# The gather's row one-hots on GpSimd in eight pieces instead of one VectorE instruction

**Profile.** How to read it: one execution, slowest core, us unless ns; L and a number is a source line. 1 busy time by engine, 2 the same in 40 slices (tenths; PEclk the granted TensorE clock), 3 DMA queues, 4 the chain that set the end, 5 groups by cost and what they waited for, 6 DMA issues and landing times.

```text
span 451.3 us, 12461 instructions
## 1 busy us (share of the span) xinstructions
PE 382.2 (85%) x4780; PEld 321.8 (71%) x4780; DVE 369.8 (82%) x1222; ACT 202.1 (45%) x436; POOL 47.3 (10%) x57
## 2 busy tenths in 40 slices
PE   0867899889988987519899989989989999977996
PEld 0635677657666877319789779779879889875895
DVE  4777987886885547897999999998999999999760
ACT  1224256345344634614824924815815816606321
POOL 2542143043044000000000000000000000000000
PEclk9979989998898998659998999998998989988899
DMA  7314342000000000323005005005004013022000
GB/s 227 88 26 137 110 156 67 1 17 17 1 0 1 0 2 2 129 91 159 3 2 200 3 3 199 0 1 197 0 25 174 0 48 151 0 94 106 4 14 13
DMA packets 14659, 27.88 MB, mean 62 GB/s; under 512 B 4770, under 2 KB 12964, under 8 KB 13476
## 3 DMA queue, kind: packets, MB, share of 16 engines
q1 hardware_dynamic: 14628, 27.46, 17.3%
HBM read 26.28 MB, written 1.18 MB: 61 GB/s over the span
## 4 chain that ended last, share of the span: by engine, by line
DVE 47%; PE 27%; issue 16%; ACT 6%; DMA 1%; DVEq 1%; POOL 1%; SPq 0%; ACTq 0%; POOLq 0%
DVE top_i L765 5%; DVE wt_hi L874 5%; PE bank L1153 4%; PE wide L1124 4%; DVE side_i L805 3%; PE bank L1062 3%; DVE top_v L761 3%; DVE qk_bits L669 2%; PE bank L971 2%; DVE pick L780 2%; DVE area L849 2%; PE wide L954 2%; DVE smax L688 2%; DVE best L776 2%; DVE pick_hi L827 2%
## 5 line engine op out<-in xcount | busy, mean ns | idle before, releaser
L1153 PE MATMUL bank<-up_sb,area 128*128 128x256 f32 x256 | 59.1, 390 | 6.7 <-ACT area L552 6.7
L1153 PEld LDWEIGHTS bank<-up_sb,area 128*128 128x128 f32 x256 | 49.2, 195 | 16.5 <-issue 6.2
L1124 PE MATMUL wide<-area 128*128 128x32 bf16 x1536 | 41.3, 179 | 18.4 <-DVE area L821 9.2
L1124 PEld LDWEIGHTS wide<-area 128*128 128x128 bf16 x1536 | 40.5, 97 | 20.6 <-DVE area L821 9.7
L523 ACT ACTIVATE area<-wide 128x512 bf16<-128x512 f32 x72 | 41.0, 598 | 7.3 <-PE wide L1101 3.7
L836 DVE TENSOR_TENSOR area<-lo_hi_k,iota_row 128x2048 bf16<-128x2048 bf16 x32 | 39.0, 1218 | 0.0
L387 POOL TENSOR_TENSOR area<-area,head_mask 128x1024 f32<-128x1024 f32 x16 | 30.0, 1897 | 79.9 <-ACT area L434 79.9
L1144 PEld LDWEIGHTS wide<-wt_hi,area 128*128 128x128 bf16 x1344 | 35.2, 96 | 3.1 <-DVE wt_hi L874 0.9
L1144 PE MATMUL wide<-wt_hi,area 128*128 128x32 bf16 x1344 | 35.6, 176 | 0.9 <-DVE wt_hi L874 0.9
L442 ACT ACTIVATE area<-area 128x1024 f32<-128x1024 f32 x16 | 16.9, 1057 | 43.1 <-DVE area L692 43.1
L954 PE MATMUL wide<-area 128*128 128x512 f32 x64 | 34.7, 673 | 1.1 <-POOL area L387 0.8
(11 more groups left out here) (160 smaller groups left out, 734.4 us busy)
## 6 DMA issues: line engine op xcount, KB each, us to landing
area<-lo_scratch SPq DMA_DIRECT2D x8, 2048.0 KB, 7.2
up_sb<-up SPq DMA_DIRECT2D x1, 2048.0 KB, 9.7
x<-x SPq DMA_DIRECT2D x1, 1024.0 KB, 5.6
area<-x_t SPq DMA_DIRECT2D x8, 128.0 KB, 2.0
wup_sb<-w_up_t SPq DMA_DIRECT2D x1, 1024.0 KB, 5.0
down_sb<-down_t SPq DMA_DIRECT2D x1, 1024.0 KB, 5.0
out<-y_out SPq DMA_DIRECT2D x8, 128.0 KB, 6.7
area<-w_kv SPq DMA_DIRECT2D x1, 512.0 KB, 3.9
```

The source lines that it names most:

```text
L1124: last = mm(bank[gather_bank(t)[q]][:, j * 2 * EC:(j + 1) * 2 * EC].rearrange("p (s q c) -> p s q c", q=4, c=4), pick_r[:, pair, :], z_par ...
L1153: last = mm(bank[2][:, 0:D], wt_e[:, c, :], up_sb[:, c, :], start=c == 0, stop=c == EC - 1)
```

**Old kernel.**

| what | value |
|---|---|
| time, median of 3 runs | 454.75 us (454.61 to 455.01) |
| profiled execution: its time, its span | 453.15 us, 451.3 us |
| TensorE matmul busy | 382.2 us (85%) |
| VectorE busy | 369.8 us (82%) |
| ScalarE busy | 202.1 us (45%) |
| GpSimd busy | 47.3 us (10%), none of it in the last 60% of the span |
| granted TensorE clock, mean | 0.92 |
| chain of work that ended last | VectorE 47%, TensorE 27%, issue 16%, ScalarE 6% |
| broadcast load of `lo_all` (2048 KB), issue to landing | 7.2 us, median of 8 |

**Task.**

```python
# 8 heads, 8 experts for each head, 45 keys on each side
scores, idx = lax.top_k(einsum('pbthn,hkpn->pbthk', q, keys), 8)
all_scores = scores[0][..., :, None] + scores[1][..., None, :]
all_indices = idx[0][..., :, None] * NUM_KEYS + idx[1][..., None, :]
sc, pk = lax.top_k(all_scores.reshape(b, t, 8, 64), 8)
indices = take_along_axis(all_indices.reshape(b, t, 8, 64), pk, axis=-1)
de, ue = down_embed[indices], up_embed[indices]
z = einsum('btd,bthkd->bthk', h, de)
z = silu(z * softmax(sc, axis=-1))
out = einsum('bthk,bthkd->btd', z, ue)
x = x + tanh(g_ffn[0]) * out
```

**Change tried.**

`mask_rows` moves from VectorE to GpSimd, for all eight tiles. One instruction over 128 x 8192 becomes eight over 128 x 1024 each, and the last of the eight signals. It runs after GpSimd's attention work, in a loop of its own, with the same two waits; VectorE's three calls of it go.

```diff
+            def mask_rows(t):
+
+                pool.wait_ge(s("lo_all_in"), 16 * (t + 1))
+                reuse(pool, "z_sel_ps", 4 * t)
+                wait_apart(pool, "pool_passed")
+                for piece in range(PAIRS // 8):
+                    pairs = slice(piece * 8, (piece + 1) * 8)
+                    last = pool.tensor_scalar(pick_r[:, pairs, :], lo_all[:, pairs, :], iota_p[:, 0:1], None, ALU.is_equal)
+                last.then_inc(s("pick_r_ready"), 1)
+
             steps(pool, attention, 2, chain, behind=1)
+            mask_rows(0)
+            with pool.Fori(1, B) as t:
+                mask_rows(t)
...
-            def mask_rows(t):
-
-                dve.wait_ge(s("lo_all_in"), 16 * (t + 1))
-                reuse(dve, "z_sel_ps", 4 * t)
-                dve.tensor_scalar(pick_r[:, :, :], lo_all[:, :, :], iota_p[:, 0:1], None, ALU.is_equal).then_inc(s("pick_r_ready"), 1)
-
...
-                if at(t, B - 2):
-                    mask_rows(B - 1)
...
-                    if not at(t, B - 2):
-                        mask_rows(t + 1)
...
-                    mask_rows(0)
```

**Estimate beforehand.** VectorE was taken to set the pace in the experts loop. 454.75 + 18 (six steady passes) + 6 (last tile) + 2 (first tile) made about 481 us, lowered to 476 for instructions slipping between pieces; range 448 to 498.

**After the run.** The edit cost 11.3% of the run time.

The changed kernel takes 507.72 us (median of 4 runs, 504.93 to 510.38), beside 454.88 us before: a ratio of 1.1132, 95% interval 1.1024 to 1.1239. It is slower by 53 us, far above the forecast 476 us and above its range. Some executions of a kernel are slower than the others: medians here are over all runs, ratios over the fast ones alone. The profiled execution has a span of 508.7 us, against 451.3 us.

The account below looks back on a forecast made before the run.

Parts of the forecast that it names:

- A piece takes 1.3 us, between a write-only instruction of 1.01 us and a two-input one of 1.9 us: GpSimd's comparison: one 1024-column piece was put at 1.3 us, so eight take 10.4 us a tile.
- The first tile adds 2 us, the last 6 us: Ends of the kernel: first tile perhaps 2 us; last gather waits for pick_r, 10.4 for 2.35 us, about 6 us.
- A steady pass loses contention only; pick_r itself comes in time: Six steady passes: net about +3 us each, from VectorE waiting for pieces; no wait for pick_r was counted.
- Five large VectorE instructions each wait out a whole piece, 6.5 us a pass, and six passes lose 18 us: Experts loop: five two-input instructions lose 5 x 1.3 us, gain 2.35; net about +3 us a pass, +18 over six.
- its rule from the attention loop: One engine waits out the other's whole instruction: a tiny VectorE tensor_scalar took 1.60 us beside GpSimd, 0.18 just after.
- The strongest way to the other side, no waits of two-input instructions and 448 us: Experts loop: VectorE does not wait, the 11 us gain comes through, ends cost only 4; about 448 us; faster 0.17.

**Why the time rose by 53 us where 21 us were forecast.**

**The main cause: one GpSimd piece takes 2.85 us undisturbed and 3.13 us in the mean, so a tile takes 24.9 us on GpSimd in place of 2.35 us on VectorE, and TensorE's gather waits for it.** In the changed kernel the gathers wait 60.5 us for GpSimd; before, they waited 9.2 us for this mask, once, at the first tile. The lateness enters in three places. The first gather starts 21.7 us later, and with the first tile alone back on VectorE the kernel took 492.3 us in place of 507.7. The last gather starts 14.2 us later after the one before it (33.6 us in place of 19.4), and stands still for 13.9 us until GpSimd is done. In the six steady passes between, which lost 22.8 us, GpSimd's work and the reload of its single input buffer follow one another, with 8.5 to 16.0 us between two tiles, and the loop from one gather through VectorE, the reload and GpSimd to the gather two tiles on takes 71.4 us. With GpSimd only passing time for 31 us a tile, and VectorE as free as before, the gathers stood 39.4 us apart and the kernel took 540.8 us: lateness alone is enough.

**A second cause: VectorE is held up.** With the same pieces run on spare tiles, and nothing waiting for them, the kernel took 480.1 us, 25 us more, 3.5 us a steady pass. VectorE's instructions were longer by 3.0 us in one pass, by 0.5 to 0.85 us in each group that was hit. In the changed kernel they were longer by some 25 us in all, more than the 18.8 us of comparisons that had left VectorE.

Point by point:

- *A piece takes 1.3 us, between a write-only instruction of 1.01 us and a two-input one of 1.9 us.* This is the step that failed. The two-input multiply was no upper bound: a one-input tensor_scalar with a per-partition scalar takes 2.85 us for the same 1024 columns, whatever the operation or the type. The term was too small by a factor of 2.4 with the holds counted (3.13 for 1.3 us).
- *The first tile adds 2 us, the last 6 us.* These two terms carried most of the miss: 21.7 and 14.2 us were measured, because a tile takes 24.9 us and not 10.4. At the first tile GpSimd started at 199.6 us, no sooner than VectorE had (198.6), and its 23.1 us lie bare ahead of the gather.
- *A steady pass loses contention only; pick_r itself comes in time.* It followed from 10.4 us a tile, and fell with it: at 24.9 us plus the reload six of the eight gathers waited, four of them in the steady passes. With only half of the columns on GpSimd (13 to 15 us a tile) only the first and the last gather waited, and the kernel took 475.2 us; so at the size I had assumed this step would probably have held, which no run shows.
- *Five large VectorE instructions each wait out a whole piece, 6.5 us a pass, and six passes lose 18 us.* The six passes lost 22.8 us, near the forecast, but that is luck: the holds were smaller than forecast (3.5 us a pass with the pieces on spare tiles, with pieces more than twice as long), and waiting for pick_r, which the forecast had at nothing, came on top. The holds also lay elsewhere: of some 25 us only 6.6 fell on wt_hi and pick_k, and most of the rest on small instructions, such as one of 128x128 with a median of 1.06 us for 0.29. None of wt_hi or pick_k was longer than its usual time by more than 0.84 us (2.06 for 1.22 us), although a piece lasts 2.85 us. It was mostly GpSimd that gave way: on the spare tiles, two pieces beside VectorE's heavy stretch took 9.6 us together. The forecast took its rule from the attention loop, where GpSimd runs a two-input instruction, and beside such a one VectorE does wait: one of 0.23 us took 2.17 beside a two-input GpSimd multiply of 2.12. The Trainium skill ("SBUF — State Buffer", Who interferes with whom) has two-input VectorE instructions contend with GpSimd instructions that read; the trace agrees, with wt_hi's three at 4.33 us for 3.49. By the same section the second to start waits for the first's whole instruction; beside the pieces the 0.84 us stand against it, and the measurement decides.
- *The strongest way to the other side, no waits of two-input instructions and 448 us*, is out: wt_hi's were held up, by up to 0.84 us each, in all four kernels in which GpSimd went through these pieces.

What stays open is the exact split of the 22.8 us lost in the six steady passes. There VectorE was busy for 8.6 us more and idle for 14.1 us more than before, and over the whole kernel it waited 50.4 us for the gather's products in place of 1.8; so an estimate from these numbers is 14 us for the late mask and 9 us for the holds. But the two overlap in the loop of 71.4 us. A run with exactly 24.9 us of harmless delay was not made.

**What to carry to other kernels.**

Before work goes to another engine, price it from a row of the same form on that engine, here tensor_scalar on GpSimd at 2.5 ns a column; a neighbouring form is no bound, even one with more inputs. Then ask whether the result's whole latency fits between its input's landing and its use, with the reload of a single buffer counted in, and look separately at the first and the last tile, where little hides it (21.7 and 14.2 us here). An idle engine is not free either: the same work with no one waiting for it still cost 25 us through VectorE.

**What the runs showed of the hardware.**

- On GpSimd a one-input tensor_scalar with a per-partition scalar was slower than a two-input tensor_tensor of the same 1024 columns: 2.85 against 1.89 us (32 bits) and 2.11 us (16 bits) at their shortest.
- VectorE and GpSimd hold each other up unequally, and it depends on GpSimd's form. A VectorE instruction of the changed kernel was up to 0.84 us longer beside tensor_scalar pieces of 2.85 us; beside one of 2048 columns (5.43 us) one of 0.23 us took 3.53. A GpSimd piece was up to 4.9 us long in the changed kernel and 5.9 us in the run on spare tiles.
- What GpSimd does matters more than how long it is busy. 224 memsets of one column stretched a VectorE comparison of 8192 columns from 2.35 us to as much as 7.86 us, while 295.5 us of GpSimd busy time, mostly powers of 8 columns, left VectorE's busy time where it was (369.7 us, 369.8 before).
